# A graph attention kernel: SyncE fetches one of each turn's 125 columns of rows, and attention terms are loaded earlier

### What is the reference?

```python
def gat_layer(x, src, dst, Ws, Wd, a_s, a_d, b):
    n = x.shape[0]
    xs = (x @ Ws).reshape(n, H, C)
    xd = (x @ Wd).reshape(n, H, C)
    al_s = jnp.einsum('nhc,hc->nh', xs, a_s)
    al_d = jnp.einsum('nhc,hc->nh', xd, a_d)
    e = jax.nn.leaky_relu(al_s[src] + al_d[dst], negative_slope=0.2)
    m = jax.ops.segment_max(e, dst, num_segments=n)
    ex = jnp.exp(e - m[dst])
    den = jax.ops.segment_sum(ex, dst, num_segments=n)
    alpha = ex / den[dst]
    msg = xs[src] * alpha[:, :, None]
    out = jax.ops.segment_sum(msg, dst, num_segments=n)
    return out.reshape(n, H * C) + b
# x = layernorm(x + edge_conv(x)); then
# h = relu(layer1(x)); h = relu(layer2(h)); h = layer3(h); out = layernorm(x + h)
```

### What does the change do?

SyncE fetches the last column (`J - 1`) of slot 0 for every turn of an attention pass but its first: it loads 16 node indices at a time into registers and issues one DMA of 272 bytes for each of the 128 rows. The eight groups of 16 are spread over the first four slots of the turn before, after each slot's store of sums. At the start of the program a DMA lays the 25 x 128 indices of those columns in rows in device memory (`row_ids`). GpSimd gathers 24 instead of 25 columns for slot 0 in these turns, and VectorE waits for both. `alpha_raw` for the next turn is now loaded after the first slot's store of the running turn, where it was loaded at the start of its own turn. The convolution pass is as before.

```diff
--- before.py
+++ after.py
@@ -45,6 +45,10 @@
 BN_EPS, LN_EPS = 1e-5, 1e-5
 SLOPE0, SLOPE1 = 0.3, 0.2
 ONE_STEP = J * 16
+BY_ROW = (0,)
+RG = 16
+ROW_GROUPS = (2, 2, 2, 2, 0)
+PASS_STEPS = ONE_STEP + (ITER - 1) * (J - 1) * 16
 
 
 def build(nc, x, src, dst, W0, b0, gamma, beta, Ws, Wd, a_s, a_d, bias, out):
@@ -71,6 +75,7 @@
         conv_dst = dram("conv_dst", (E + NPAD, C))
         gat_dst = dram("gat_dst", (E + NPAD, 2))
         msgs = dram("msgs", (CHUNKS, P, C * J))
+        row_ids = dram("row_ids", (ITER, P), i32)
 
 
         src_ids = sb("src_ids", [P, EPP + JI], i32)
@@ -221,6 +226,9 @@
         conv_gathered = [sem(f"conv_gathered{k}") for k in range(SLOTS)]
         gat_gathered = [sem(f"gat_gathered{k}") for k in range(SLOTS)]
         ein_loaded, msgs_stored = sem("ein_loaded"), sem("msgs_stored")
+        ids_turned = sem("ids_turned")
+        rows_landed = [sem(f"rows_landed{k}") for k in range(len(BY_ROW))]
+        rows_here = [sem(f"rows_here{k}") for k in range(len(BY_ROW))]
         sums_stored = [sem(f"sums_stored{k}") for k in range(2)]
         msgs_loaded = [sem(f"msgs_loaded{k}") for k in range(2)]
         terms_loaded = [sem(f"terms_loaded{k}") for k in range(2)]
@@ -292,6 +300,10 @@
                 sp.dma_start(t[:, :], v.partition_broadcast(P)).then_inc(in_w0, 16)
             sp.dma_start(src_ids[:, 0:EPP], src.rearrange("(p j) -> p j", j=EPP)).then_inc(in_src, 16)
             sp.dma_start(src_ids[:, EPP:EPP + JI], src.rearrange("(p j) -> p j", j=EPP)[:, 0:JI]).then_inc(in_src, 16)
+            with nc.allow_non_contiguous_dma(reason="ids of whole columns, one per partition, laid in rows"):
+                for n, b in enumerate(BY_ROW):
+                    sp.dma_start(row_ids.rearrange("(i n) p -> n p i", n=len(BY_ROW))[n],
+                                 src.rearrange("(p i b j) -> b j p i", i=ITER, b=SLOTS, j=J)[b, J - 1]).then_inc(ids_turned, 16)
             for l in range(LAYERS):
                 sp.dma_start(ws[:, l, :], Ws[l]).then_inc(in_w, 16)
                 sp.dma_start(wd[:, l, :], Wd[l]).then_inc(in_w, 16)
@@ -409,21 +421,62 @@
             sums_are_stored(1, CHUNKS // 2)
             sums_are_stored(0, CHUNKS // 2 + 1)
 
+            def fetch_rows(it, g):
+
+                n = g // (P // RG)
+                first = g % (P // RG) * RG
+                _, picked = nc.values_load_multi_w_load_instructions(
+                    row_ids[bass.ds(len(BY_ROW) * (it + 1) + n, 1), first:first + RG], engines=(mybir.EngineType.SP,),
+                    min_val=0, max_val=N - 1, skip_runtime_bounds_check_because="ids of nodes lie in 0..N-1")
+                for i, node in enumerate(picked):
+                    sp.dma_start(slot_rows[first + i:first + i + 1, BY_ROW[n], J - 1, :],
+                                 table[bass.ds(node, 1), :]).then_inc(rows_landed[n], 16)
+
+            def rows_are_here(n):
+                sp.wait_ge(rows_landed[n], 16 * P)
+                sp.sem_clear(rows_landed[n])
+                sp.sem_inc(rows_here[n], 1)
+
+            def fetch_step(L, it, b):
+
+                done = sum(ROW_GROUPS[:b])
+                for g in range(done, done + ROW_GROUPS[b]):
+                    if g % (P // RG) == 0:
+                        held(slot_ready, (L + 1) * CHUNKS + (it + 1) * SLOTS + BY_ROW[g // (P // RG)] + 1)
+                    fetch_rows(it, g)
+
             def gat_layer(L):
                 write_table(1, (L + 1) * PAIRS)
                 held(firsts_gathered, 16 * (L + 2))
                 with nc.allow_non_contiguous_dma(reason="two values per partition"):
                     sp.dma_start(gatd_p[:, 0:1, :].rearrange("p a r -> p (a r)"), first_rows[:, C + 2:ROW]).then_inc(firsts_written, 16)
                 held(firsts_written, 16 * (L + 2))
-                with sp.Fori(0, ITER) as it:
+
+                def load_alphas(it):
                     held(alpha_free, L * ITER + it + 1)
                     sp.dma_start(alpha_raw[:, :, :], gatd_p[:, bass.ds(it * JI, JI), :]).then_inc(alpha_loaded, 16)
+
+                def turn(it, fetching):
                     for b in range(SLOTS):
                         K = (L + 1) * CHUNKS + it * SLOTS + b
                         store_sums(K, it * JI + b * J, 0)
 
                         sums_are_stored(0, K + 1 - CHUNKS // 2)
-
+                        if fetching and b == 0:
+                            load_alphas(it + 1)
+                        if fetching:
+                            fetch_step(L, it, b)
+                    if fetching:
+                        rows_are_here(0)
+
+                load_alphas(0)
+                with sp.Fori(0, ITER - 1) as it:
+                    turn(it, True)
+                turn(ITER - 1, False)
+
+            sp.wait_ge(ids_turned, 16 * len(BY_ROW))
+            for n in range(len(BY_ROW)):
+                sp.sem_inc(rows_here[n], 1)
             with sp.Fori(0, LAYERS) as L:
                 gat_layer(L)
 
@@ -483,13 +536,13 @@
 
                 gather(first_rows[:, 0:width], source, first_ids[:, 0:1]).then_inc(firsts_gathered, 16)
 
-            def edge_turn(gathered, K0, it):
+            def edge_turn(gathered, K0, it, by_row=()):
 
 
                 for b in range(SLOTS):
                     pool.wait_ge(slot_ready, K0 + it * SLOTS + b + 1)
                     pool.sem_inc(pool_turn, 1)
-                    for j in range(J):
+                    for j in range(J - (b in by_row)):
                         gather(slot_rows[:, b, j, :], table, ring_ids[:, b * J + j:b * J + j + 1])\
                             .then_inc(gathered[b], 16)
 
@@ -576,8 +629,9 @@
                     scatter_alphas(PAIRS - 1, k)
                 table_done((L + 2) * PAIRS)
                 gather_firsts(table, ROW)
-                with pool.Fori(0, ITER) as it:
-                    edge_turn(gat_gathered, (L + 1) * CHUNKS, it)
+                edge_turn(gat_gathered, (L + 1) * CHUNKS, 0)
+                with pool.Fori(1, ITER) as it:
+                    edge_turn(gat_gathered, (L + 1) * CHUNKS, it, BY_ROW)
             complete_first_rows(LAYERS)
             with pool.Fori(0, PAIRS) as it:
                 for k in range(2):
@@ -1142,7 +1196,12 @@
                     dve.drain()
                     for b in range(SLOTS):
                         K = L * CHUNKS + it * SLOTS + b
-                        dve.wait_ge(gat_gathered[b], ONE_STEP * (L * ITER + it + 1))
+                        if b in BY_ROW:
+                            dve.wait_ge(gat_gathered[b], L * PASS_STEPS + it * (ONE_STEP - 16) + ONE_STEP)
+                            dve.sem_inc(dve_turn, 1)
+                            dve.wait_ge(rows_here[BY_ROW.index(b)], L * (ITER - 1) + it + 1)
+                        else:
+                            dve.wait_ge(gat_gathered[b], ONE_STEP * (L * ITER + it + 1))
                         v.tensor_tensor(logit0[:, :, :], slot_rows[:, b, :, C:C + 2].rearrange("p j h -> p h j"),
                                         alpha_e[:, :, 1 + b * J:1 + (b + 1) * J], ALU.add)
                         dve.drain()
```

### What does the profiler show before the change?

One profiled execution on the slowest core, in us unless ns is written; L12 is line 12 of the kernel. 1 busy time (PEld: TensorE's weight loads), 2 busy tenths in 40 slices (PEclk: granted clock), 3 DMA queues, 4 the chain that ended last, 5 costly groups with the idle time before them and its releaser, 6 DMA issues. The chain is left out here.

```text
span 17882.5 us, 50795 instructions
## 1 busy us (share of the span) xinstructions
PE 500.3 (3%) x2474; PEld 326.5 (2%) x2474; DVE 5783.0 (32%) x6778; ACT 3530.9 (20%) x3367; POOL 13328.3 (75%) x13656
## 2 busy tenths in 40 slices
PE   1000000001220000000001000000001000000000
PEld 1000000000110000000001000000001000000000
DVE  1433333335852222222221222222221222222223
ACT  0211111113741111111111111111111111111111
POOL 6777777777777777777777777777777777777776
DMA  7333333334732222222221222222221222222222
GB/s 300 89 82 80 79 81 81 79 79 150 256 128 51 56 58 56 56 56 58 56 53 41 56 56 56 58 56 56 58 56 36 56 58 56 56 58 56 56 56 51
DMA packets 598129, 1347.98 MB, mean 75 GB/s; under 512 B 238801, under 2 KB 259218, under 8 KB 597474
## 3 DMA queue, kind: packets, MB, share of 16 engines
q0 software_dynamic: 428640, 459.97, 16.1%
q1 hardware_dynamic: 169472, 887.87, 13.1%
HBM read 679.96 MB, written 666.95 MB: 75 GB/s over the span
## 5 line engine op out<-in xcount | busy, mean ns | idle before, releaser
L447 POOL DMA_INDIRECT rows<-table,ring_ids x12500 | 11829.2, 946 | 3831.1 <-issue 3810.5
L1146 DVE TENSOR_TENSOR logit<-rows,alpha_e 128x50 f32<-128x50 f32 x375 | 93.8, 250 | 6692.3 <-DMA rows<-table,ring_ids 6692.3
L688 ACT ACTIVATE banks<-exps 128x825 f32<-128x825 f32 x750 | 618.1, 857 | 7154.6 <-DVE exps L1164 7154.6
L1171 DVE TENSOR_TENSOR_SCAN S<-banks,X 128x1716 f32<-128x1716 f32 x375 | 1399.3, 3731 | 28.4
L1167 DVE TENSOR_TENSOR X<-rows,banks 128x1600 f32<-128x1600 f32 x375 | 1120.0, 2987 | 755.4 <-ACT X L691 755.4
L696 ACT COPY stage_rows<-S 128x1650 f32<-128x1650 f32 x375 | 1233.0, 3288 | 0.0
L968 DVE TENSOR_TENSOR z<-rows,banks 128x1600 f32<-128x1600 f32 x125 | 373.1, 2985 | 1228.0 <-DMA rows<-table,ring_ids 1225.3
L654 ACT ACTIVATE z<-z 128x1600 f32<-128x1600 f32 x125 | 192.1, 1537 | 2118.7 <-DVE z L968 2118.7
L695 ACT COPY stage_rows<-run_max 128x50 f32<-128x50 f32 x375 | 88.8, 237 | 2628.3 <-DVE S L1171 2628.3
L960 DVE COPY X<-banks 128x64 f32<-128x64 f32 x125 | 34.8, 278 | 1438.4 <-ACT X L650 1438.4
L447 POOL DMA_INDIRECT node_rows<-sums,end_ring x392 | 389.8, 994 | 127.2 <-issue 119.7
(11 more groups left out here) (223 smaller groups left out, 4061.4 us busy)
## 6 DMA issues: line engine op xcount, KB each, us to landing
sums<-stage_rows SPq DMA_DIRECT2D x438, 850.0 KB, 3.5
rows<-table,ring_ids POOLq DMA_INDIRECT x12500, 2.5
conv_dst<-z SPq DMA_DIRECT2D x25, 4000.0 KB, 26.4
ein<-conv_dst SPq DMA_DIRECT2D x125, 800.0 KB, 4.3
msgs<-z SPq DMA_DIRECT2D x125, 800.0 KB, 3.6
sums<-rows SPq DMA_DIRECT2D x62, 850.0 KB, 3.9
ein<-msgs SPq DMA_DIRECT2D x63, 800.0 KB, 5.1
rows<-msgs SPq DMA_DIRECT2D x62, 800.0 KB, 5.4
```

Source lines behind the costliest of these rows:

```text
L447: return pool.indirect_dma_start(out=out_, out_offset=None, in_=table_, in_offset=at(col))
L688: nc.scalar.activation(FP4[:, h, :, 1:J1], exps[:, 0, h, None, :].to_broadcast([P, CH + 1, J]), ACT.Exp)
L1171: v.tensor_tensor_scan(S[:, :], FP, X[:, :], 0.0, ALU.mult, ALU.add).then_inc(gat_sum, 1)
```

### How long did it take before?

| | before |
|---|---|
| time, median of 3 | 17853.26 us |
| time of the profiled execution | 17884.25 us |
| its span | 17882.5 us |
| GpSimd (POOL) busy | 13328.3 us, 75% of the span |
| VectorE (DVE) busy | 5783.0 us, 32% |
| ScalarE (ACT) busy | 3530.9 us, 20% |
| TensorE (PE) busy | 500.3 us, 3% |
| DMA, software queue (GpSimd's gathers) | 428640 packets, 16.1% of 16 engines |
| DMA, hardware queue (SyncE's) | 169472 packets, 13.1% |

### What happened to the run time?

The edit hardly moved the run time (-0.45%).

The changed kernel takes 17766.9 us (median of 6 runs, 17762.59 to 17796.42), the kernel before 17851.86 us beside it (also 6 runs): a ratio of 0.9955, 95% interval 0.9945 to 0.9965, so 85 us or 0.5% faster. The prediction said 17768 us.

A forecast was written before the change was run, and what follows sets the result against it. GpSimd's back-to-back gathers were taken to bound the three attention passes: 17853 us, minus 90 for 72 dropped gathers, plus 5 for transposing indices at the start, gives 17768 us, range 17748 to 17830.

The forecast's parts named there:

- The cause: In the three attention passes GpSimd's back-to-back gathers, 1.253 us each, are the limit; dropping 72 takes off 90 us.
- The early terms: In the attention passes, loading terms earlier only moves VectorE's 825.8 us of waiting to its wait for gathers.
- SyncE's room: Per attention turn, 128 row fetches take about 67 of SyncE's 136 us waiting, leaving roughly 69 for eight index loads.
- The start: At program start, transposing 3200 indices in SyncE's queue takes an estimated 8 us, part hidden; 5 us counted.
- The other side: SyncE rows at 1.4 us each lengthen attention turns from 156 to about 199 us, near 20950 us; chance slower 0.19.

### Why was the prediction right, and where its terms were off?

**The cause.** GpSimd's gathers were the limit of the attention passes, and the prediction had that right. GpSimd issues them one behind the other, 1.253 us for each before and after the change, and the change takes 72 of them away: 72 x 1.253 = 90 us. Measured: the three passes became 92.5 us shorter in the traces. Divided by the time of one gather, the second pass lasted 3138.5 gathers before and 3114.8 after, a difference of 23.7 where 24 were dropped. With the gathers dropped and nothing fetched in their place the kernel took 17761.0 us, with the fetches 17766.9 us, and the pass lasts 3114.8 gather times in both; so the gain is that of the dropped gathers, and putting the work on SyncE cost 6 us by the medians, which the runs don't tell from nothing.

**The early terms.** The prediction gave the earlier load of the attention terms no share, because VectorE's wait for terms (825.8 us) lay ahead of its longer wait for gathers. The runs agree: with the early load alone the kernel took 17844.9 us beside 17849.5 us, with the row fetches alone 17765.4 us, the full gain. In the changed kernel VectorE's wait for terms went to 66.8 us and its wait for rows from 6692.3 to 7363.0 us.

**SyncE's room.** The prediction set 128 row fetches of 0.52 us, 67 us, and eight loads of indices of unknown cost against SyncE's 136 us of waiting a turn. The outcome was right, the sizes were not: a row takes 0.42 us, 54 us for 128, and a load of 16 indices 1.11 + 1.95 = 3.06 us, 24 us for eight, where the prediction had only a bound of some 8 us for one. With what lies between them, some 5 us, the fetches filled 83 us of SyncE's waiting a turn, and 52 us were left. The 0.52 us was the distance of two issues of 238 KB and 224 KB, which themselves took 0.33 and 1.11 us; the issue of one row of 272 bytes takes 0.22 us.

**The start.** This is the term that was mis-sized. The prediction put the transposition of the indices at 8 us, by the time that 127 single elements take to issue (0.31 us), and counted 5 of them as lasting. The transposition's own issue took 0.62 us; what cost time was the issue behind it, 16.11 us in place of 0.47, twice the 8. Part of that was won back, as a later issue no longer took 5.02 us, and SyncE came 9.3 us later to the zeros, GpSimd 10.0 us later to its first gather for the edges (224.3 against 214.3 us), and the first attention pass began 5.7 us later. Between two other kernels, without the transposition and with it, whose gathers took the same 1.250 us, that pass began 8.1 us later. So 6 to 8 us last, near the 5 that were counted, though not by the prediction's working.

**The closeness of the number.** 17768 us against 17766.9 us is closer than the terms were known, and that is luck. The spans differ by 87.8 us between the traces before and after, and by 81.8 us between the early load alone and the kernel with the gathers dropped and nothing fetched; the forecast 85 lies between the two.

**The other side.** The prediction priced a SyncE that can't keep up at some 199 us a turn and 20950 us. It didn't come to that with one column, but the mechanism is real: with two columns fetched by SyncE a turn took 194.8 us, and the kernel 20442.6 us in its one run. By the cost of one column, two need 2 x 84 + 20 = 188 us of SyncE in a turn that GpSimd could do in 154 us; and VectorE's first slot of a turn then waits for SyncE's rows, and SyncE for that slot's sums, which adds waiting of its own each turn. With one column the change stands 52 us of SyncE's waiting a turn away from that edge.

### What carries over to other kernels?

Where one engine issues indirect gathers back to back and is the limit, as here, taking one off it is worth its full issue period, as long as the engine that gets the work has idle time in the same turn; read that time from the waits of its queue. Price the work in the instructions it becomes, register loads and single-row issues, and expect the gain to turn into a loss when the idle time is used up: here one column won 85 us, a second one lost 2676 us. Before an earlier load is credited with a gain, look for the next wait behind the one that it removes.

### What did the runs show of the hardware that was not expected?

A DMA of one 272-byte row with its address in a register takes SyncE 0.42 us where many follow one another, and it makes two packets: the hardware queue's packets (first number) went from 172688 without the fetches to 191120 with them, 18432 = 2 x 9216.

```profile
q1 hardware_dynamic: 172688, 887.88, 13.3%
```

```profile
q1 hardware_dynamic: 191120, 890.42, 13.4%
```

A load of 16 indices from device memory into registers took 1.95 us, 122 ns a register. The Trainium skill, page "Runtime: NRT & Kernel Launch", section "Instruction fetch mechanics", gives about 200 ns a register, also for many at once, from which 3.2 us would be the estimate for 16. The trace shows less, and the trace decides.

SyncE's turn with its 128 fetches written out is brought from memory again and again: the instruction queue moved 455 packets and 3.73 MB, 0.1% of the DMA engines' time, against 16 packets and 0.12 MB before, and 26 packets in the kernel that differs only by SyncE's fetches left out.

```profile
q14 instruction: 455, 3.73, 0.1%
```

The same section of the Trainium skill says that a taken branch to a target outside the pages held makes the sequencer fetch them by DMA first; the count here, some six packets for each of the 72 looped turns, fits that, though it doesn't tell a fetch at the branch from fetches along the long turn, and no run here shows what one costs SyncE.
